# One program block instead of four in a transformer layer, with the heads' loads two tiles further ahead in the last stage

**Profiler page.** How to read it: one execution, slowest core, us unless ns; L and a number is a source line. 1 busy time by engine, 2 the same in 40 slices (tenths; PEclk the granted TensorE clock), 3 DMA queues, 4 the chain that set the end, 5 groups by cost and what they waited for, 6 DMA issues and landing times. The chain is left out here.

```text
span 2006.6 us, 35447 instructions
## 1 busy us (share of the span) xinstructions
PE 1873.4 (93%) x10049; PEld 1559.5 (78%) x10050; DVE 1465.4 (73%) x2779; ACT 1147.0 (57%) x2415; POOL 688.8 (34%) x537
## 2 busy tenths in 40 slices
PE   6999999879999999999899999999997999978999
PEld 4688888658888778888788888788886988866777
DVE  7777776358878778788678787788775666656775
ACT  3255553247666666766566666666765776751221
POOL 1167611072210521212421105212104676638763
PEclk9999999989999999999999999999998999988999
DMA  6233332241221111311212211211215898957742
GB/s 243 86 126 120 116 120 74 80 114 38 75 66 47 54 44 49 83 51 39 59 38 74 64 47 50 53 48 33 85 43 188 300 304 293 313 203 260 264 157 94
DMA packets 139147, 230.53 MB, mean 115 GB/s; under 512 B 29937, under 2 KB 71025, under 8 KB 132472
## 3 DMA queue, kind: packets, MB, share of 16 engines
q1 hardware_dynamic: 63584, 141.41, 21.0%
q10 hardware_dynamic: 60568, 62.11, 10.2%
q0 software_dynamic: 14848, 25.26, 4.4%
HBM read 173.97 MB, written 67.31 MB: 120 GB/s over the span
## 5 line engine op out<-in xcount | busy, mean ns | idle before, releaser
L889 ACT ACTIVATE pt_hi<-p_tr 128x512 fp32r<-128x512 f32 (+3 forms) x640 | 342.4, 535 | 279.1 <-PE p_tr L1039 264.5
L971 DVE TENSOR_TENSOR pt_lo<-p_tr,pt_hi 128x512 fp32r<-128x512 f32 (+3 forms) x640 | 390.2, 610 | 122.0 <-ACT pt_hi L889 115.3
L875 ACT ACTIVATE prob<-p_s,row_min 128x512 f32<-128x512 f32 (+3 forms) x640 | 397.5, 621 | 85.7 <-DVE row_min L964 39.1
L1039 PE MATMUL p_tr<-cst,prob 128*128 128x128 f32 x2176 | 344.2, 273 | 7.2 <-issue 6.8
L1039 PEld LDWEIGHTS p_tr<-cst,prob 128*128 128x128 f32 x2176 | 271.0, 141 | 65.8 <-issue 7.9
L73 PE MATMUL p_o<-pt_hi,v_hi 128*128 128x512 f32 (+3 forms) x640 | 285.3, 446 | 35.8 <-DVE head_out L989 34.1
L803 POOL TENSOR_TENSOR q_hi<-pair_raw,cst 128x512 fp32r<-128x512 f32 x64 | 82.5, 1290 | 665.5 <-PE p_s L1018 591.4
L947 DVE TENSOR_REDUCE chunk_min<-p_s 128x1 f32<-128x512 f32 (+1 forms) x384 | 251.6, 656 | 36.3 <-PE p_s L1018 30.0
L1016 PE MATMUL p_s<-k_hi,q_hi 128*128 128x512 f32 (+3 forms) x640 | 240.6, 376 | 23.0 <-POOL k_lo L806 13.9
L75 PE MATMUL p_o<-pt_hi,v_lo 128*128 128x512 f32 (+3 forms) x640 | 235.3, 368 | 0.0
L1018 PE MATMUL p_s<-k_hi,q_lo 128*128 128x512 f32 (+3 forms) x640 | 234.4, 366 | 0.0
(11 more groups left out here) (205 smaller groups left out, 3828.6 us busy)
## 6 DMA issues: line engine op xcount, KB each, us to landing
pair_raw<-in_wgu SPq DMA_DIRECT2D x32, 1024.0 KB, 7.8
qk_heads<-t SPq DMA_DIRECT2D x80, 256.0 KB, 2.4
pair_raw<-qk_heads SPq DMA_DIRECT2D x80, 256.0 KB, 3.3
inv_cols<-inverse_sums ACTq DMA_DIRECT2D x64, 256.0 KB, 3.2
o_heads<-head_out ACTq DMA_DIRECT2D x64, 256.0 KB, 2.3
pair_raw<-o_heads SPq DMA_DIRECT2D x16, 1024.0 KB, 5.8
dn_raw<-in_wdn ACTq DMA_DIRECT2D x30, 512.0 KB, 6.1
expert_rows<-rows_out ACTq DMA_DIRECT2D x32, 384.0 KB, 4.0
```

The lines of the kernel that those rows point to most:

```text
L875: nc.scalar.activation(prob[:, at:at + w], p_s[:, m % SRING, 0:w], ACT.Exp, bias=row_min[:, row % NRING:row % NRING + 1], scale=-1.0, accu ...
L889: nc.scalar.activation(pt_hi[:, m % PRING, x:TG], p_t[:, m % TRING, x:TG], ACT.Copy)\
L971: v.tensor_tensor(pt_lo[:, m % PRING, x:TG], p_t[:, m % TRING, x:TG], pt_hi[:, m % PRING, x:TG].bitcast(F32), ALU.subtract).then_inc(pt_re ...
L1039: last = nc.tensor.transpose(p_t[:, m % TRING, i * P:(i + 1) * P], prob[:, at:at + P], ident)
```

**Starting point.**

| what | value |
| --- | --- |
| median of 3 runs | 2006.75 us (2001.51 to 2007.65) |
| profiled execution: time, span | 2008.39 us, 2006.6 us |
| PE busy | 1873.4 us (93%) |
| DVE busy | 1465.4 us (73%) |
| ACT busy | 1147.0 us (57%) |
| POOL busy | 688.8 us (34%) |
| mean granted clock of PE | 0.979 |

**Task.**

```python
xn = _layernorm(x)                       # x: 1 x 2048 x 512, float32
# attention: 16 query heads, 4 key/value heads, head size 128, rotary q and k
q, k = rope(xn @ Wq + bq), rope(xn @ Wk + bk);  v = xn @ Wv + bv
wei = softmax(where(causal, q @ k.T / sqrt(16), -inf))
s = (wei @ v) @ Wo + bo
# experts: 32 of them, 6 chosen per token, at most 192 tokens each, inner size 256
scores = sqrt(softplus(xn @ gate_w.T));  topk of scores + bias, weights normalised, times 1.5
routed = sum_k weight_k * (silu(xb @ w_gate.T) * (xb @ w_up.T)) @ w_down.T
shared = clip(silu(xn @ sg.T) * (xn @ su.T), -10, 10) @ sd.T
out = x + s * silu(routed + shared)
```

**Modification.** All four functions put their work into one block. What the block's end ordered is ordered by waits on semaphores, and buffers that had been separate share memory, so that a later stage's buffers are free when its first loads start. The first experts' weights are split into parts by GpSimd. The first token transposes are placed eight units before the end of attention. The routing weights are reduced earlier on VectorE, before the positions are read; the shared expert's rows are stored from ScalarE's queue. The last stage has four PSUM banks for two, rounds the heads of its first two tiles before the last experts' rows are evicted, and issues the heads' loads four tiles ahead of the store beside them, for two.

```diff
@@ build
-        project(nc, ins, d, keep)
+        block = ctx.enter_context(nc.Block())
+        early = project(nc, ins, d, keep, block)
...
-        attend(nc, ins, d, keep)
...
-        experts(nc, ins, d, keep)
-        combine(nc, ins, d, keep, out)
+        parts, mlp, mix = attention_parts(nc, keep), expert_parts(nc, keep), mix_parts(nc, keep)
+        attention = attend(nc, ins, d, keep, block, early, parts, mlp)
+        experts(nc, ins, d, keep, block, early, attention, mlp, mix)
+        combine(nc, ins, d, keep, out, block, mlp, mix)
@@ project
-            for t in range(NT):
-                sp.wait_ge(down_evicted, t + 1)
-                sp.dma_start(d["shared"][t * P:(t + 1) * P, :], row_out[:, t % 4, :]).then_inc(row_stored[t % 4], 16)
-            for k in range(4):
-                sp.wait_ge(row_stored[k], 16 * 8)
...
+                    act.wait_ge(down_evicted, t + 1)
+                    act.dma_start(d["shared"][t * P:(t + 1) * P, :], row_out[:, t % 4, :]).then_inc(row_stored[t % 4], 16)
...
+            for k in range(K):
+                link(v.tensor_tensor(rc, hot(k), score, ALU.mult))
+                link(v.tensor_reduce(wk[:, k, :], rc, AX.X, ALU.add))
+
             dve.wait_ge(pos_ready, 1)
@@ attend
+            if not more and u == JU - OPENING:
+                yield ("experts",)
...
+        sp.wait_ge(early["wv_ready"], 2)
+        for k in range(4):
+            sp.wait_ge(early["row_stored"][k], 16 * 4)
         with sp.Fori(0, KV) as j:
...
+        pool.wait_ge(scores_ready, JU * KV + SCORE_CREDIT)
+        for e in range(2):
+            whole = lambda m: m.rearrange("p c (u v) -> p (c u) v", v=P)
+            pool.wait_ge(mlp["gu_loaded"][e], 16)
+            nc.gpsimd.tensor_tensor(whole(mlp["gu_hi"][e]), whole(mlp["gu_raw"][:, e, :, :]),
+                                    ones.unsqueeze(1).to_broadcast([P, NC * 2 * I // P, P]), ALU.mult).then_inc(split_hi, 1)
+            pool.wait_ge(split_hi, 24 * KV + e + 1)
+            nc.gpsimd.tensor_tensor(mlp["gu_lo"][e], mlp["gu_raw"][:, e, :, :], mlp["gu_hi"][e].bitcast(F32),
+                                    ALU.subtract).then_inc(mlp["first_gu"], 1)
...
+        dve.wait_ge(early["down_psum"], NT)
+        v.memset(mask[:, 0:TG - P], 0.0).then_inc(mask_ready, 1)
...
+        pe.wait_ge(early["down_evicted"], NT)
+        for_each_head(pe, head)
@@ experts
+        mix["round_heads"](act, 0, 0)
+        evict(E - 2, 0)
+        store(E - 2, 0)
+        mix["round_heads"](act, 1, 1)
+        evict(E - 1, 1)
+        store(E - 1, 1)
@@ combine
+    BANKS = 4
...
+        def step(t, b, heads_ahead):
+            if heads_ahead:
+                load_heads(t + 4, b)
+            load_shared(t + 2, b)
+            store(t, b)
+            load_x(t + 2, b)
+        for b in range(2):
+            load_heads(2 + b, b)
...
+        def step(t, q, ahead):
+            if ahead:
+                rest_of_heads(t + 2, q % 2)
+            blend(t, q % 2)
+            if ahead:
+                next_slots(t + 2, q % 2)
+            finish(t, q % 2, q)
```

More of the change, by code:

```diff
@@ L43 @@
 ROPED = HEADS + KV
+UNITS = [4 * (r + 1) for r in range(NG)]
+BEFORE = [sum(UNITS[:r]) for r in range(NG)]
+HU = sum(UNITS)
+PRING, NRING = 4, 8
 C_ID, C_MASK, C_UPPER, C_ONES, C_ITEM, C_BASE = 0, 128, 256, 384, 512, 544
@@ L649, in _, with attention_parts, attend @@
                     last.then_inc(down_psum, 1)
[L652 to L663, removed]
+    return {"turned": rot_ready, "row_stored": row_stored, "scattered": scattered, "xn_stored": xn_stored, "wv_ready": wv_ready,
+            "shared_ready": shared_ready, "down_psum": down_psum, "down_evicted": down_evicted}
+def attention_parts(nc, keep):
+    with ExitStack() as ctx:
+        sb = lambda n, s, dt=F32: ctx.enter_context(nc.sbuf_tensor(n, s, dt))
+        m = {"prob": sb("prob", [P, HU * TG])}
+        m |= {n: sb(n, [P, PRING, TG], F32R) for n in ("pt_hi", "pt_lo")}
+        m |= {n: sb(n, [P, 2, TG]) for n in ("inv_cols", "head_out")}
+        m |= {"mask": sb("mask", [P, TG]), "chunk_min": sb("chunk_min", [P, NRING, 4]), "row_min": sb("row_min", [P, NRING]),
+              "chunk_sum": sb("chunk_sum", [P, NG, 4, NG])}
+        m |= {n: sb(n, [P, NG, 4]) for n in ("row_sum", "inv_sum")}
+    return m
+def attend(nc, ins, d, keep, block, early, parts, mlp):
     JU = G * HU
-    SRING, TRING, PRING, NRING = 5, 2, 4, 8
+    SRING, TRING = 5, 2
     LAG = 2
@@ new lines, in attend @@
+    OPENING = 8
+    sem = keep["semaphore"]
+    band = lambda k: keep["bands"][:, k, :]
+    q_raw, k_raw = (keep["pair_raw"][:, b, :].rearrange("p (r n) -> p r n", r=NG) for b in range(2))
+    v_raw = keep["rows_raw"][:, :].rearrange("p (n c) -> p n c", c=HD)
+    token_rows = keep["rows_raw"][0:HALF, :].rearrange("p (b h c) -> p b h c", b=2, h=2)
+    q_hi, k_hi = keep["left"][:, :], keep["right"][:, 0:T]
+    q_lo, k_lo = band(2), band(3)
+    v_hi, v_lo = (band(k).rearrange("p (n c) -> p n c", c=HD) for k in range(2))
@@ new lines, in attend, with rows @@
+    sum_chain, inv_ready, inv_stored = sem("sum_chain"), sem("inv_ready"), sem("inv_stored")
+    cols_loaded = [sem(f"cols_loaded{b}") for b in range(2)]
+    pv_done, out_ready = sem("pv_done"), sem("out_ready")
+    index_loaded = sem("index_loaded")
+    out_stored = [sem(f"out_stored{b}") for b in range(2)]
+    SCORE_CREDIT, PV_CREDIT = HU, 16
+    groups = [(g, r) for g in range(G) for r in range(NG)]
+    def rows(g, r):
+        return [(i, 16 * g + 4 * r + i, r + 1) for i in range(4)]
@@ new lines, in chunk_index, with first_key, width, prob_at @@
+    def chunk_index(g, r, i, c):
+        return HU * g + BEFORE[r] + i * (r + 1) + c
+    def first_key(r, i, c):
+        return TG * c - (TG // 2 if i == 0 and c == r > 0 else 0)
+    def width(r, i, c):
+        return (first_key(r, i, c + 1) if c < r else TG * r + P * (i + 1)) - first_key(r, i, c)
+    def prob_at(r, i, key):
+        return TG * (BEFORE[r] + i * (r + 1)) + key
+    def unit_index(g, r, k):
+        return HU * g + BEFORE[r] + k
+    def first_row(r, k):
+        return max(0, k - 4 * r)
@@ new lines, in attend, with turns @@
+    chunks = [(g, r, i, c) for g in range(G + 1) for r in range(NG) for i in range(4) for c in range(r + 1)]
+    opening = [("chunk", *c) for c in chunks[:AHEAD - HOLD]]
+    def turns(more):
+        made = AHEAD - HOLD
+        for u, (g, r, k) in enumerate((g, r, k) for g, r in groups for k in range(UNITS[r])):
+            if k == LAG - 1 and (g, r) != groups[0]:
+                yield "out", *groups[NG * g + r - 1], 0
+            yield "unit", g, r, k
+            if not more and u == JU - OPENING:
+                yield ("experts",)
+            want = u + 1 + AHEAD - HOLD + sum(u >= a for a in EXTRA)
+            want = min(want, JU) if u + 1 + AHEAD - HOLD < JU else u + 1 + AHEAD - HOLD
+            for c in chunks[made:want] if more or made < JU else []:
+                yield "chunk", *c
+            made = max(made, want)
+        yield "out", *groups[-1], 0
@@ new lines, in late_chunks, with for_each_head, _, load @@
+    def late_chunks():
+        return chunks[AHEAD - HOLD - EXP_LAG:AHEAD - HOLD]
+    def for_each_head(engine, do):
+        with engine.Fori(0, KV - 1) as j:
+            do(j, True)
+        do(KV - 1, False)
+    @block.sync
+    def _(sp):
+        def load(j, g, r):
+            if g == 0:
+                sp.wait_ge(k_split, 4 * j + r + 1)
+                sp.dma_start(k_raw[:, r:r + 1, :], d["qk"][bass.ds(HEADS + j, 1), :, r * TG:(r + 1) * TG]
+                             .rearrange("a p n -> p a n")).then_inc(k_loaded[r], 16)
+            sp.wait_ge(q_split, 16 * j + 4 * g + r + 1)
+            sp.dma_start(q_raw[:, r:r + 1, :], d["qk"][bass.ds(G * j + g, 1), :, r * TG:(r + 1) * TG]
+                         .rearrange("a p n -> p a n")).then_inc(q_loaded[r], 16)
+            if g == 0:
+                sp.wait_ge(v_split, 4 * j + r + 1)
+                sp.dma_start(v_raw[:, 4 * r:4 * r + 4, :],
+                             d["v"].rearrange("(n p) c -> p n c", p=P)[:, 4 * r:4 * r + 4, bass.ds(j * HD, HD)])\
+                  .then_inc(v_loaded[r], 16)
+        sp.wait_ge(early["wv_ready"], 2)
+        for k in range(4):
+            sp.wait_ge(early["row_stored"][k], 16 * 4)
+        with sp.Fori(0, KV) as j:
+            for r in range(NG):
+                load(j, 0, r)
+            for g, r in groups[NG:]:
+                load(j, g, r)
+        sp.wait_ge(early["scattered"], 16 * NT * K)
+        sp.dma_start(keep["index"].rearrange("p (e h) -> p e h", h=2), d["slot_token"].rearrange("(e p h) o -> p e (h o)", e=E, h=2)).then_inc(index_loaded, 16)
+        sp.wait_ge(q_split, 16 * KV + 4)
+        sp.wait_ge(k_split, 4 * KV + 4)
+        for e in range(2):
+            sp.dma_start(mlp["gu_raw"][:, e, :, :], ins["wgu"][e]).then_inc(mlp["gu_loaded"][e], 16)
+        sp.wait_ge(bank_filled, JU * KV - HU + UNITS[0])
```

(149 more changed lines are left out.)

1201 lines of the change are left out of this document (503 added, 698 removed).

**Outcome.** Faster: a run takes 2.6% less time than it did.

| | before | after |
| --- | --- | --- |
| median time | 2005.42 us (2001.51 to 2007.65, 4 runs) | 1953.57 us (1948.32 to 1956.1, 4 runs) |
| profiled span | 2006.6 us | 1950.7 us |
| PE busy | 1873.4 us (93%) | 1861.7 us (95%) |
| mean granted clock of PE | 0.979 | 0.991 |

The ratio is 0.974, with a 95% interval of 0.9714 to 0.9767: the change makes the kernel 2.6% faster, about 52 us.

A forecast was written before the change was run, and what follows sets the result against it. The prediction took TensorE to bound the kernel inside each stage and credited only the three seams: 2006.75 - 12 - 16 - 21 = 1957.75 us, with 1957 us as the likeliest, range 1936 to 1983 us.

The forecast's parts named there:

- The seams pay, the steady stages don't change.: Whole kernel: gains come only at the three seams between the four program blocks, 12, 16 and 21 us; TensorE's in-stage work stays.
- First seam, 12 us: Projection to attention: TensorE's 13.87 us idle mostly goes as loads and splits run under the shared expert; 12 us credited.
- the softmax chain of the first short rows: Start of attention: this chain remains, as VectorE's mask is still built after the last matmul; no gain credited.
- Second seam, 16 us: Attention to experts: 17.8 us lost; transposes, weight splits and the third expert's load move earlier; 16 us credited.
- Third seam, 21 us: Experts to last stage: 22.3 us lost, 13.86 us of it idle before the first matmul, plus a second gap; 21 us credited.
- four banks close the second gap: Start of last stage: four banks let TensorE run on while the gathers come in; part of the 21 us credit.
- Nothing else moves on TensorE's path.: Outside the three seams: the earlier loads and the last tile's end change nothing on TensorE's path; no time credited.
- The strongest way to the other side: Last stage: heads' loads queued before stores stretch a tile from 11.5 to 15 us; kernel about 2014 us; slower 0.04.

**Why the prediction was right.**

The forecast was 1957 us with a range of 1936 to 1983, and the kernel took 1953.57 us. The main cause is the one that was named: at three seams TensorE had no operands, because the next stage's loads and roundings began only when the stage before had ended. With the three block ends put back in the changed kernel it took 1982.3 us, 28.8 us more by the medians and 25.5 us by the ratios to the kernel before. With no block end but one wait, so that attention's first q, k and v loads leave only when the shared expert's last row is evicted, it took 1972.8 us, 19.3 us more by the medians and 16.7 us by the ratios, with 12.6 us of idle TensorE in it. So the price of the first seam is the chain from load to first matmul, and the end of the block costs there because it holds that chain back. At the other two seams, where the operands were already loaded, the ends put back left TensorE idle for 2.38 and 4.67 us.

What stays of the gain with the block ends in place, about 27 us, is read from traces and was not undone piece by piece: between attention and the first expert's weights there are 2.4 us where there were 9.56 (the first experts' weights are split during attention), TensorE is idle 4.67 us before the last stage where it was 13.86 (the heads are loaded and rounded before the experts end), the gap of 5.97 us before the second output tile is gone, and the q and k tiles are 6.4 us faster.

Step by step:

- "The seams pay, the steady stages don't change." Three credits, of 12, 16 and 21 us, were to make 49 us; between the two profiled executions there are 55.9, and 52 between the medians. The steady stages did change a little, as told under the last steps.
- First seam, 12 us. This is the term that was sized wrong most: it is worth 16 to 18 us (18.2 us against the kernel before, 16.4 us against the one with late loads). The prediction took only the 13.87 us gap, less something, and held that the softmax chain of the first short rows stays as it was. Attention's first matmul came 17.5 us earlier and its first transpose 21.6 us earlier, of which 3.4 us had come before the seam. The chain shrank too, from 16.2 us (410.3 to 426.5) to 12.1 (392.8 to 404.9): all parts of q and k were there, and TensorE came into it at full clock. With the one late wait on the loads put in, the first transpose came 16.4 us later again.
- Second seam, 16 us. Close. In the 43 us behind attention's last transpose TensorE runs 258 matmuls where it ran 161, and the 97 more are worth 15.2 us at the pace of 1451 in 227 us. The 9.56 us between attention and the first expert's weights went, and a wait of 3.44 us for gathered rows (1546.47 us) shrank to 0.47 (1513.81 us), as the third expert's loads left at 1490.8 us, before the first expert's matmuls. From their first to their last matmul the experts took 8.5 us less (272.5 before, 264.0 after), but not all of that belongs to the seam: some 3 us of it are two slow experts in the middle of the stage before the change, behind a wait of 2.41 us at 1667.6 us that was 0.51 us after the change (1678.4 us).
- Third seam, 21 us. The net is right and two of its terms are not. The first gap of 13.86 us went, and the stage itself, from its first to its last matmul, became 7.1 us shorter. The step that failed is that four banks close the second gap and let TensorE run on while the gathers come in. With two banks in the changed kernel it took 1957.7 us, the same within the intervals, and in the profiled execution no tile waited; a few us in executions with late gathers are not excluded. By the trace of the kernel before, the second gap, 5.97 us, was ScalarE's rounding of the second tile's heads behind the first tile's gate, and it went with the new order of that work. The other term is the pace of a tile, 11.81 us in place of 11.53.
- "Nothing else moves on TensorE's path." Wrong, by terms that nearly cancel. The q and k tiles became 6.4 us faster, 4.3 us of it by placement: the kernel before with its q and k weights shifted by 32 bytes and nothing else took 216.9 us for these tiles in place of 221.2. The 16 output tiles became 0.28 us slower each, 4.5 us in all; in the changed kernel with its operands shifted by 32 bytes it was 0.11 us each. Attention from its first to its last transpose took 2.6 us longer, which is within what it varies by between the eight kernels profiled (1082.5 to 1090.0 us). And the end now hangs on the gathers of the last tile:

```profile
1938.25 1.47 POOL L1476 DMA_INDIRECT chosen<-expert_rows,slot_now  x1 [0.31 <-issue]
...
1941.21 0.75 DVE L1507 SCALAR_TENSOR_TENSOR mixed<-chosen,weight_now,rows_raw 128x512 f32<-128x512 f32 x1 [2.36 <-DMA chosen<-expert_rows,slot_now]
...
1945.93 0.63 ACT L1484 ACTIVATE gate<-mixed 128x512 f32<-128x512 f32 x1 [8.70 <-DVE mixed L1507]
```

  These lines of the changed kernel show VectorE waiting for the last gather while TensorE finishes at 1944.4; 6.3 us follow TensorE's last matmul, where 4.1 did before.
- The strongest way to the other side, the sync engine's in-order queue stretching an output tile to 15 us. It did not happen, because the loads stand four tiles ahead of the store. With them two tiles ahead in the otherwise unchanged new kernel a tile took 19.8 us in the mean and the kernel 2061.0 us, in one run. The danger was real and even larger than put, and the "two tiles further ahead" of the change is what removes it.

TensorE's clock is part of what a seam costs. In 35 us around the third seam the granted clock was 0.74 before, with matmuls of 512 columns 0.43 us apart behind the gap, the 1.2 GHz level, and it is 1.00 after. The Trainium skill, TensorE: Matmul & The Clock Gate, "What's actually happening", says that the default state is throttled and activity releases it; the traces agree, as each gap of 12 to 14 us was followed by such matmuls. In the changed kernel the seams themselves show no gap; a wait of 2.24 us at the second expert, 8 us behind the second seam, was followed by a granted clock of 0.85 over the next 11 us, and one of 2.08 us before the last expert's last matmuls was not followed by a lower clock.

**What to carry to other kernels.**

Look at a stage boundary as a chain of its own: first load, first rounding, first matmul. Move the head of that chain into the stage before, and don't expect much from taking away the block's end alone: one late wait on the first loads brought back 17 to 19 us with no block end in the program. When work is reordered on one engine, check which in-order queue now stands in a cycle with it: here a load two tiles ahead, behind the store of the tile before, in place of four tiles ahead, turned a gain of 52 us into a loss of 51, in one run.

**What the hardware showed that was not expected.**

The start of a weight operand within its partition changes TensorE's pace. In the kernel before, a q or k tile of twelve 512-column matmuls took 2.80 us; with the q and k weights starting 32 bytes later and nothing else changed it took 2.75 us, and the kernel 0.9974 of its time (0.995 to 0.9997). For an output tile of 49 matmuls it was 11.81 us in the changed kernel and 11.64 us with its operands moved by 32 bytes. By the sizes of the tensors the slower starts are 32 bytes beyond a multiple of 64 and the faster ones at one, but only these two shifts were run, so that 64 is the number that counts is not shown. The Trainium skill, SBUF — State Buffer, "Operand start alignment", says that an operand must start at a multiple of its element size and that this is a matter of legality, not speed; all these starts are legal by it, and the runs here add that they are not equally fast. The other 0.11 us between 11.64 and the 11.53 of the kernel before are unexplained.

With the heads' loads two tiles ahead in the changed kernel, a 1 MB load of head outputs was usable 5.0 to 9.7 us after its issue, 7.7 in the median of 13, and 9.7 us in a tile where it was issued among six gathers. Its median to landing was 7.6 us there, 4.9 in the changed kernel and 5.8 in the kernel before. So a sum that chains such loads should not take its figure from a kernel where they stand elsewhere; which of the other transfers makes them slower was not tested.
